# Second attention: the weighted values summed by a tree of additions instead of one strided reduction

### What does this kernel compute?

```python
x = x + _L1_attn_ref(_layernorm(x, axis=-1), L1_attn_weight_qkv, L1_attn_weight_out)

def _L1_attn_ref(x, weight_qkv, weight_out):      # x: (l, n, e) = (8, 512, 512)
    qkv = jnp.einsum('lne,fe->lnf', x, weight_qkv)
    q, k, v = jnp.split(qkv, 3, axis=-1)          # 16 heads of 32; q is scaled
    attn = jnp.einsum('lnhd,mnhd->nhlm', q, k)
    attn = jnp.where(causal, attn, -jnp.inf)
    attn = jax.nn.softmax(attn, axis=-1)
    out = jnp.einsum('nhlm,mnhd->lnhd', attn, v).reshape(l, n, e)
    return jnp.einsum('lne,fe->lnf', out, weight_out)
```

### What was edited?

With m rows of weighted values, the one reduction over m is replaced by additions of whole rows: the upper half is added onto the lower half until two rows are left, whose sum is written to the result. With m = 1 the product is written to the result directly. The semaphore count of a chunk is adapted to the number of steps.

```diff
-                steps.mark(dve.tensor_tensor(prod[:, 0:m, :]..., vs,
-                                             e[:, 0:m, :].unsqueeze(3).broadcast_to([P, m, HEADS, HD]), ALU.mult))
-                steps.wait()
-                dve.tensor_reduce(ao[:, l % Q_RING, :], prod[:, 0:m, :].rearrange("p m c -> p c m"), AX.X, ALU.add)\
-                    .then_inc(ao_ready, 1)
+                weights = e[:, 0:m, :].unsqueeze(3).broadcast_to([P, m, HEADS, HD])
+                if m == 1:
+                    dve.tensor_tensor(ao[:, l % Q_RING:l % Q_RING + 1, :]..., vs, weights, ALU.mult).then_inc(ao_ready, 1)
+                    return
+                steps.mark(dve.tensor_tensor(prod[:, 0:m, :]..., vs, weights, ALU.mult))
+                steps.wait()
+
+                while m > 2:
+                    half = m // 2
+                    steps.mark(dve.tensor_tensor(prod[:, 0:half, :], prod[:, 0:half, :], prod[:, m - half:m, :], ALU.add))
+                    steps.wait()
+                    m -= half
+                dve.tensor_tensor(ao[:, l % Q_RING, :], prod[:, 0, :], prod[:, 1, :], ALU.add).then_inc(ao_ready, 1)
...
-            PER_TURN = POS * 10
+            PER_TURN = POS * (PER_COMBINE + 6) + sum((m - 1).bit_length() for m in range(1, POS + 1))
```

More of the change, by code:

```diff
@@ L1406, in average @@
                 vs = v[:, bass.ds(side * POS, m), :].rearrange("p m (h d) -> p m h d", h=HEADS)
-                steps.mark(dve.tensor_tensor(prod[:, 0:m, :].rearrange("p m (h d) -> p m h d", h=HEADS), vs,
-                                             e[:, 0:m, :].unsqueeze(3).broadcast_to([P, m, HEADS, HD]), ALU.mult))
-                steps.wait()
-                dve.tensor_reduce(ao[:, l % Q_RING, :], prod[:, 0:m, :].rearrange("p m c -> p c m"), AX.X, ALU.add)\
-                    .then_inc(ao_ready, 1)
+                weights = e[:, 0:m, :].unsqueeze(3).broadcast_to([P, m, HEADS, HD])
+                if m == 1:
+                    dve.tensor_tensor(ao[:, l % Q_RING:l % Q_RING + 1, :].rearrange("p m (h d) -> p m h d", h=HEADS),
+                                      vs, weights, ALU.mult).then_inc(ao_ready, 1)
+                    return
+                steps.mark(dve.tensor_tensor(prod[:, 0:m, :].rearrange("p m (h d) -> p m h d", h=HEADS), vs, weights,
+                                             ALU.mult))
+                steps.wait()
+                while m > 2:
[4 more added lines that the diff above has]
+                dve.tensor_tensor(ao[:, l % Q_RING, :], prod[:, 0, :], prod[:, 1, :], ALU.add).then_inc(ao_ready, 1)
             PER_COMBINE = 3
-            PER_TURN = POS * 10
+            PER_TURN = POS * (PER_COMBINE + 6) + sum((m - 1).bit_length() for m in range(1, POS + 1))
             first_combined = (LEAD + 1, LEAD + 2, LEAD + 3, LEAD + 4, LEAD + 6, LEAD + 8, LEAD + 10, LEAD + 11, 2 * POS)
```

### What does the profiler show before the change?

How to read it: one execution, slowest core, us unless ns; L and a number is a source line. 1 busy time by engine, 2 the same in 40 slices (tenths; PEclk the granted TensorE clock), 3 DMA queues, 4 the chain that set the end, 5 groups by cost and what they waited for, 6 DMA issues and landing times. The chain is left out here.

```text
span 3110.6 us, 34808 instructions
## 1 busy us (share of the span) xinstructions
PE 2740.2 (88%) x10129; PEld 1352.0 (43%) x10130; DVE 1593.6 (51%) x3246; ACT 811.2 (26%) x1544; POOL 848.4 (27%) x1222
## 2 busy tenths in 40 slices
PE   7999999999889999599999798989958998388886
PEld 3433344334434554244444343434424444266664
DVE  6677666775422322122222399999886666022221
ACT  4456544664311111011111121121202221011110
POOL 1111111110012121123323332332002777444443
PEclk9999999999889999799999899989978888699998
DMA  4000000000411101042232311110004111299996
GB/s 162 1 1 0 0 0 0 0 0 0 138 57 14 27 14 14 27 156 91 88 94 88 105 41 34 34 34 20 1 20 122 56 59 44 73 259 254 260 260 165
DMA packets 108324, 218.76 MB, mean 70 GB/s; under 512 B 25696, under 2 KB 35040, under 8 KB 108256
## 3 DMA queue, kind: packets, MB, share of 16 engines
q10 hardware_dynamic: 34368, 89.67, 9.4%
q0 software_dynamic: 32640, 62.60, 8.5%
q1 hardware_dynamic: 41248, 65.67, 6.9%
HBM read 159.23 MB, written 58.64 MB: 70 GB/s over the span
## 5 line engine op out<-in xcount | busy, mean ns | idle before, releaser
L1228 PE MATMUL d_qkv_p<-w_p,d_xnT 128*128 128x512 f32 x768 | 346.8, 596 | 3.2 <-ACT d_xnT L1287 3.2
L341 ACT ACTIVATE a_w<-a_sc,a_shift 128x256 f32<-128x256 f32 (+3 forms) x512 | 242.2, 524 | 138.4 <-PE a_sc L226 133.3
L1000 PE MATMUL c_up<-w,c_xgT 128*128 x576 | 274.3, 599 | 1.6 <-ACT c_xgT L1026 1.6
L639 PE MATMUL b_up<-b_xnT,w_p 128*128 128x512 f32 x512 | 242.7, 637 | 14.0 <-DVE b_hT L846 14.0
L1624 POOL DMA_INDIRECT table<-e_token_now,e_slot_now x192 | 207.2, 1079 | 62.1 <-issue 62.1
L172 POOL TENSOR_TENSOR a_carrier<-a_eps 128x1 f32<-128x1 f32 x128 | 28.5, 222 | 699.1 <-ACT a_w L341 699.1
L1228 PEld LDWEIGHTS d_qkv_p<-w_p,d_xnT 128*128 128x128 f32 x768 | 142.1, 191 | 160.0 <-issue 156.3
L1245 PE MATMUL d_op<-d_wo,d_aoT 128*128 128x512 f32 x256 | 135.1, 677 | 66.7 <-ACT d_aoT L1305 66.7
L226 PE MATMUL a_sc<-a_q,a_k 96*128 96x256 f32 (+3 forms) x512 | 168.7, 394 | 9.5 <-ACT a_k L322 6.2
L639 PEld LDWEIGHTS b_up<-b_xnT,w_p 128*128 128x128 f32 x512 | 104.1, 206 | 146.4 <-issue 129.8
L226 PEld LDWEIGHTS a_sc<-a_q,a_k 96*128 96x128 f32 x512 | 84.2, 192 | 174.5 <-ACT a_w L341 123.6
(11 more groups left out here) (264 smaller groups left out, 4674.7 us busy)
## 6 DMA issues: line engine op xcount, KB each, us to landing
wg_ring<-in_w_gate_dram ACTq DMA_DIRECT2D x60, 384.0 KB, 4.9
wu_ring<-in_w_up_dram ACTq DMA_DIRECT2D x60, 384.0 KB, 6.2
wd_ring<-in_w_down_dram ACTq DMA_DIRECT2D x60, 384.0 KB, 7.2
expert_rows<-c_y ACTq DMA_DIRECT2D x72, 256.0 KB, 2.0
X<-in_x_dram SPq DMA_DIRECT2D x8, 1024.0 KB, 5.1
rows<-b_xn SPq DMA_DIRECT2D x8, 1024.0 KB, 6.5
rows<-e_xn SPq DMA_DIRECT2D x8, 1024.0 KB
out_dram<-X SPq DMA_DIRECT2D x8, 1024.0 KB, 4.3
```

Source lines behind the costliest of these rows:

```text
L341: nc.scalar.activation(w[:, s % 3, r, P * kc:SEQ], sc[:, r % 2, P * kc:SEQ], ACT.Relu, bias=shift[:], scale=ATTN_SCALE).then_inc(sc_taken, 1)
L639: ins = pe.matmul(up[:, 2 * (f % 2) + k, :], w[:, c, P * f:P * (f + 1)], xnT[:, c, :], start=(c == 0), stop=(c == CC - 1))
L1000: ins = pe.matmul(up[:, p, :], xgT[:, p, P * c:P * (c + 1)], w13[:, bass.ds(e * CC + c, 1), :].rearrange("p a f -> p (a f)"), start=(c == ...
L1228: ins = pe.matmul(qkv_p[:, j, :], xnT[:, l % 2, P * c:P * (c + 1)], w_p[:, c, C * j:C * (j + 1)], start=(c == 0), stop=(c == CC - 1))
```

### How fast was the old version?

| what | value |
|---|---|
| time, median of 3 runs | 3099.75 us (3091.93 to 3108.12) |
| span of the profiled execution | 3110.6 us (its own time apart from the profiler is not recorded) |
| mean granted TensorE clock, 1764 to 2330 us | 0.93 |
| 1764 to 2330 us (566 us): PE busy | 492.04 us |
| 1960 to 2000 us (40 us): PE, DVE busy | 40.00, 38.55 us |
| 2000 to 2040 us (40 us): PE, DVE busy; clock | 32.87, 38.66 us; 0.87 |
| 2200 to 2240 us (40 us): PE, DVE busy | 39.34, 29.83 us |
| 1770 to 2330 us: PE idle until aoT (L1305) was there | 66.7 us in 12 waits, the longest 25.1 |
| 1770 to 2330 us: DVE idle until the exponentials (L1301) were there | 21.4 us in 6 waits, the longest 9.4 |
| 1770 to 2330 us: DVE idle until gathered expert rows were there | 9.1 us in 3 waits |

### Faster or slower?

Run time went down by 1.6%.

| | before | after |
|---|---|---|
| time, median of 4 runs each (us) | 3101.03 (3091.93 to 3108.12) | 3053.65 (3049.43 to 3057.90) |
| span of the profiled execution (us) | 3110.6 | 3046.9 (its own time 3049.43) |
| second attention: start of its first scores to start of its last output addition (us) | 547.9 | 505.7 |

The ratio is 0.984, with a 95% interval of 0.9815 to 0.9865: 47.4 us less between the medians, 42 to 57 us by the interval. The two spans differ by more, 63.7 us, but 17.3 us of that lie ahead of the stage: the first scores start at 1776.41 us before and at 1759.08 after, and no code up to there was changed. The length of the stage, from one trace of each kernel, is therefore the better measure of the change, and it fell by 42.2 us.

The account below looks back on a forecast made before the run. DVE was taken to set the second attention's pace, with PE limiting what comes through. Nearly 13 us from each of three chunks plus 7 to 10 from the last, less new waits, gave 46 us: 3054 us, range 3038 to 3072.

Parts of the forecast that it names:

- DVE sets the pace: Second attention: DVE is busy nearly all the time, so all 124.2 us of L1410's reductions count, except where DVE waits.
- The additions cost as much as multiplications of their sizes: Sums replacing L1410's reductions: 17 additions a chunk, 17.6 us, 70.6 us in four chunks, leaving 53.6 of 124.2 us.
- The first three chunks give back nearly all of their 13 us each: Second attention: a middle chunk's DVE time falls from about 133 to 120 us, still a little more than PE.
- In the last chunk DVE waits for PE: Second attention, last chunk: DVE waits for exponentials behind PE in light tiles; only 7 to 10 us of saving counts.
- Together 46 us: Whole second attention: the chunks' savings sum to 46 to 49 us, less a little for new waits, giving 46 us.
- the new waits: Second attention: new waits on PE take only a little from the 46 to 49 us, leaving 46 us.
- the hand-over between 36 more instructions: DVE in the second attention: 36 more instructions at an estimated 0.03 us each take back about one us.
- PE limits what comes through: Second attention: undisturbed, PE needs 14.61 us a tile, 117 us a chunk, 468 us for 32 tiles.
- The way to no gain: Second attention: PE drops in clock or falls out of step, the whole saving becomes waits, time stays at 3100 us.

### Why was the prediction right?

The main cause of the measured gain: the one reduction read the m rows of weighted values 2048 bytes apart, which from four rows on cost 1.6 times what the same reduction costs over neighbours, and it stood on DVE (VectorE), which set the pace of the stage. With only the reduction's order of reading altered, so that it sums neighbours, the 32 reductions fell from 124.2 to 81.7 us, the stage by 39.5 us and the program to 3065 us; the change as a whole took the stage down by 42.2 us and the program from 3101 to 3054 us. The prediction said 3054 us.

*DVE sets the pace, so all of the reduction is on the path, except where DVE itself waits.* Right. Of 42.5 us taken from DVE by the altered order alone, 39.5 us appeared in the stage.

*The additions cost as much as multiplications of their sizes, 70.6 us in all, and leave 53.6 us.* Right to the tenth: the additions took 70.6 us, and the reductions that they replace 124.2. An addition of 2048 elements took 2292 ns. The Trainium skill, "VectorE: DVE Perf Modes", section "The perf-mode tier table (the rule you actually need)", gives 2293 ns for such an operation on two fp32 tensors, and the trace agrees. The order of reading makes 42.5 of the 53.6 us. The other 11.1 come from the smaller number of rows, 28 rows added in a chunk in place of 36 read, less what nine more instructions a chunk cost; the sum for one row is gone altogether. In the stage they brought only 2.8 us (508.4 to 505.7): DVE's waits for the exponentials are 4.4 us longer than with the reduction over neighbours, and a wait of 2.4 us before the second pass of DVE's loop, told of below, comes on top. The times of the whole program, 3065 and 3054 us, come from two comparisons whose ratios overlap (0.9828 to 0.9899 and 0.9815 to 0.9865), so how much of those 11 us reaches the end is not settled.

*The first three chunks give back nearly all of their 13 us each.* Nearly: 11.6, 10.9 and 13.5 us. In the first, DVE waited 1.6 us longer for the exponentials of its tiles with few rows (13.5 us against 11.9). In the second, DVE stood idle for 2.39 us before the first instruction of the second pass of its loop over the two middle chunks, which in the kernel before followed without a wait. The prediction had no such term. In the code this instruction stands behind a wait for gathered expert rows, but these are not the cause: DVE had already waited for the same gathers 15 us earlier, to combine their rows (the instruction at L1357). What the traces show of it stands in the last section.

*In the last chunk DVE waits for PE (TensorE), and 7 to 10 us come through.* Slightly too much: 6.2 us, because the waits for the exponentials there grew from 9.6 to 14.8 us, and those for PE's last outputs by 1.2 us.

*Together 46 us.* The stage gave 42.2 us by the traces, 4 us less than the sum; the new waits are the term that was sized too small. Of the 53.6 us taken from DVE, 6.8 went into longer waits for the exponentials, 1.2 into those for PE's last outputs, 2.4 into the wait before the loop's second pass and, by the prediction's estimate, about 1 into the hand-over between 36 more instructions, which leaves 42. The whole program gave 47.4 us between the medians, with an interval of 42 to 57 us that holds the stage's 42.2 as well; where the other 5 us come from is not shown. By the stage alone the time would have been 3059 us (3101 less 42.2); that the median came out at the forecast to a fraction of a microsecond is luck.

*PE limits what comes through, at 117 us a chunk.* Right, and shown: with all additions but the last one left out, another 51.2 us of DVE's work, the program fell by only 22.6 us and the stage by 30.8 us. Its two middle chunks took 116.3 and 114.1 us, close to the 117, PE was busy in all of that time, and DVE waited 45.7 us for exponentials in the stage where the changed kernel waits 28.2.

*The way to no gain: PE drops in clock or falls out of step, and the saving turns into waits.* It did not come. In the changed kernel the middle chunks take 126 and 123 us, still more than PE's 117, and DVE waits for no exponentials in them; over the stage these waits grew by 6.8 us. The clock granted to PE rose, from 0.93 in the stage before to 0.96, and to 0.99 with only the last addition kept (window of the stage, columns as in the windows above, before and then after):

```profile
1776.00:2325.00 549.00, 480.05 (x1252) 220.95 (x1250) 497.88 (x519) 111.95 (x218) 138.68 (x162) 0.93 0.09 26
1759.00:2265.00 506.00, 468.36 (x1252) 217.57 (x1250) 443.97 (x552) 112.68 (x218) 162.76 (x162) 0.96 0.10 28
```

PE was busy 12 us less with the same 1252 instructions. In the kernel before, an output projection that came after a wait of 7.13 us took 6.42 us, and one without a wait 3.60 us: fewer waits made PE's own work shorter too.

```profile
2026.21 6.42 PE L1245 MATMUL d_op<-d_wo,d_aoT 128*128 128x512 f32 x8 [7.13 <-ACT d_aoT L1305]
```

On the strided reading a page bears as well. The Trainium skill, "SBUF — State Buffer", section "Door 1: The DMA port swizzle", says that accesses that stay in one 16-byte line of SBUF run at full rate and each that goes to a new line pays. For four and more rows the trace agrees in kind: 3712 ns against 2286 over neighbours. For two rows it does not: 1234 ns against 1220, although the elements of each sum lie 2048 bytes apart there too.

### What carries over to other kernels?

A reduction over rows that lie far apart in SBUF cannot be priced by its element count alone; here the order of reading added over 60% from four rows on. Compare its mean time with that of an operation of the same size that reads neighbours; here one stood in the same profile (L1387). Where the rows are whole and contiguous, a tree of additions of halves reads in order and handles one row less. Before counting the gain, set the engine's new total beside that of the engine next to it: once the two were nearly level here, 51 us more taken from DVE brought 31 us in the stage.

### What was not expected of the hardware?

The strided reduction's penalty comes in a step. With rows 2048 bytes apart, two rows cost 1234 ns (1220 over neighbours), three 1910 (1753), but four 3712 (2286) and eight 7187 (4420): from four rows on 1.62 to 1.63 times. No run here tells why it begins there, and none has rows at another distance.

A reduction over neighbours was no dearer than an addition of the same size: 2286 ns for 2048 elements read against 2292 for 2048 sums of two. The Trainium skill, "VectorE: DVE Perf Modes", section "Rules for kernel authors", calls `tensor_reduce` the slowest operation of the engine; that did not hold for the reduction as such in these runs.

Shortening the last instruction of a loop uncovered a wait. In the three kernels that end DVE's loop over the middle chunks with an addition of 0.69 us, DVE stood 2.39 to 2.41 us before the next pass, whatever the kernel's pace, and the first copy of the pass started 3.08 to 3.10 us after the start of that addition. With a reduction of 7.19 us (before) or 4.42 us (over neighbours) in its place the copy followed at once; here over neighbours:

```profile
2026.27 4.42 DVE L1411 TENSOR_REDUCE d_q<-d_prod 128x512 f32<-128x4096 f32 x1
2030.60 0.14 DVE L1338 COPY d_carrier<-d_minus_half 128x1 f32<-128x1 f32 x1
```

This fits a delay of about 3.1 us for the return to the loop's start, an estimate from these starts, which a longer last instruction covers. In all five traces a packet of the DMA queue for instructions is in transfer about 1 us after that last instruction starts (in the changed kernel at 2021.2 us, inside the wait), so it may be that the loop's code is fetched anew; no run isolates the cause.
